# Gated hidden values held in two column halves, with casts, loads and small scale work moved to other beats

### What is the reference?

```python
def _L0_attn_ref(x, w_qkv, w_out, q_gamma, k_gamma):      # x: 4 x 512 x 512, 16 heads of 32
    ...
    q = rmsnorm(q, q_gamma)
    k = rmsnorm(k, k_gamma)
    ...
    q = q * cos + rotate_half(q) * sin
    k = k * cos + rotate_half(k) * sin
    ...
    scores = jnp.einsum('bhqd,bhkd->bhqk', q, k) / np.sqrt(HD)
    scores = jnp.where(mask[None, None, :, :], scores, NEG)
    attn = jax.nn.softmax(scores, axis=-1)
    out = jnp.einsum('bhqk,bhkd->bhqd', attn, v)
    out = out.transpose(0, 2, 1, 3).reshape(b, n, H)
    return jnp.einsum('bnh,hm->bnm', out, w_out)
...
def _L0_ffn_ref(x, wq_gate, s_gate, wq_up, s_up, wq_down, s_down):   # hidden width 1408
    ...
    gate = _qlinear(x, wq_gate, s_gate)
    gate = jax.nn.silu(gate)
    up = _qlinear(x, wq_up, s_up)
    return _qlinear(gate * up, wq_down, s_down)
x = L0_attn_x
xn = _layernorm(x, axis=-1)
s = _L0_attn_ref(xn, ...)
g = _silu(_L0_ffn_ref(xn, ...))
x = x + s * g
```

### Which lines change?

A row block of a batch's hidden values is no longer one tile of 11 x 512 columns: the columns are split in two halves of 256 with buffers of their own, and a half is loaded and split in three pieces of 4, 4 and 3 blocks (six pieces a batch in place of eleven blocks). In the code `v` numbers the pieces: 0 to 2 are the first half of batch 0, 3 to 5 the second, and so on. The beats of loads, splits and down products are new, one down weight block is loaded a beat, and the pieces of batches 2 and 3 are split from the second row tile of a batch in the tail on. The value buffer has three slots for head groups in place of four, which makes the room. In the tail the first two row blocks are loaded ahead of the last group's reciprocals, and the last output projection and its stores come one row tile later. At the start GpSimd makes the rotary tables a beat later and the gate scales four beats later. Some lines that only move tile addresses are left out here.

```diff
-VR = 4
+VR = 3
...
+NW = 2 * P
...
-CHUNKS = ((0, 1, 2), (3, 4, 5), (6, 7, 8), (9, 10))
+CHUNKS = ((0, 4), (4, 8), (8, MT))
+NC = len(CHUNKS)
...
-        ht_l0 = sb("ht_l0", [P, MT, N], F32R)
-        held_b = sb("held_b", [P, AT_XR - 2 * WG - MT * N])
-        ht_h0 = sb("ht_h0", [P, MT, N], F32R)
-        held_c = sb("held_c", [P, AT_CG - AT_XR - MT * N])
-        ht_l1 = sb("ht_l1", [P, MT, N], F32R)
-        held_d = sb("held_d", [P, AT_KST - AT_CG - MT * N])
-        ht_h1 = sb("ht_h1", [P, MT, N], F32R)
+        ht_l0 = sb("ht_l0", [P, MT, NW], F32R)
+        held_k = sb("held_k", [P, WG - MT * NW])
+        ht_l1 = sb("ht_l1", [P, MT, NW], F32R)
+        held_b = sb("held_b", [P, AT_XR - 3 * WG - MT * NW])
+        ht_h0 = sb("ht_h0", [P, MT, NW], F32R)
+        ht_h1 = sb("ht_h1", [P, MT, NW], F32R)
...
-        LOAD_WD = {45: (0, 1), 46: (2, 3), 47: (4, 5), 49: (6, 7), 50: (8, 9), 51: (10,)}
-        LOAD_HF = {53: (0, 1), 54: (2, 3), 55: (4, 5), 57: (6, 7, 8), 58: (9, 10),
-                   60: (11, 12, 13), 61: (14, 15, 16), 62: (17, 18, 19), 63: (20, 21)}
-        CAST_WD = {46: (0,), 47: (1,), 48: (2, 3), 49: (4, 5), 50: (6,), 51: (7,), 52: (8,), 53: (9,), 54: (10,)}
-        SPLIT_HF = {54: (0,), 55: (1,), 56: (2, 3), 57: (4, 5), 58: (6, 7), 59: (8, 9), 60: (10,),
-                    62: (11, 12), 63: (13, 14), 64: (15, 16, 17, 18, 19, 20, 21)}
-        DOWN_AT = {58: ((0, 0, 4),), 59: ((0, 4, 8),), 60: ((0, 8, MT),), 61: ((1, 0, MT),), 62: ((2, 0, MT),)}
-
+        LOAD_WD = {45 + m: m for m in range(MT)}
+        LOAD_HF = {53: (0,), 54: (1,), 55: (2,), 57: (3,), 58: (4,), 59: (5,),
+                   61: (6,), 62: (7,), 63: (8,), 64: (9, 10, 11)}
+        SPLIT_HF = {54: (0,), 55: (1,), 56: (2,), 59: (3,), 60: (4,), 61: (5,), 64: (6, 7)}
+        DOWN_AT = {57: ((0, 0, 4),), 58: ((0, 4, 8),), 59: ((0, 8, MT), (1, 0, 3)), 60: ((1, 3, 8),),
+                   61: ((1, 8, MT), (2, 0, 4)), 62: ((2, 4, 8),), 63: ((2, 8, MT),)}
+        LATE_SPLIT = {0: (8,), 1: (9,), 2: (10,), 3: (11,)}
+        for b in range(2, B):
+            LATE_SPLIT.update({4 * (b - 1) + t: tuple(2 * NC * b + v for v in part)
+                               for t, part in ((1, (0, 1, 2)), (2, (3, 4)), (3, (5,)))})
...
-            def load_hf(b, m):
-                sp.dma_start(hf_raw[b % 2][:, m, :], hf_dram[b, m]).then_inc(hf_in[m], 16)
+            def load_hf(v):
+
+                b, a, (m0, m1) = v // (2 * NC), v // NC % 2, CHUNKS[v % NC]
+                raw = hf_raw[2 * (b % 2) + a][:, m0:m1, :]
+                src = hf_dram[b, m0:m1, :, a * NW:(a + 1) * NW].rearrange("m p n -> p m n")
+                sp.dma_start(raw, src).then_inc(hf_in[v % (2 * NC)], 16)
...
-                for m in LOAD_WD.get(c, ()):
-
+                if c in LOAD_WD:
+
+                    m = LOAD_WD[c]
                     sp.wait_ge(qkv_full, 52 if m < 6 else 56)
                     load_wd(m)
-                for n in LOAD_HF.get(c, ()):
-                    b, m = divmod(n, MT)
-                    if b == 0:
-
-                        sp.wait_ge(qkv_full, 60 if m < 6 else NB)
-                        sp.wait_ge(hf_out[m % 2], 16 * (m // 2 + 1))
+                for v in LOAD_HF.get(c, ()):
+                    if v < 2 * NC:
+
+                        sp.wait_ge(qkv_full, 60 if v < NC else NB)
                     else:
 
                         sp.wait_ge(tk_full, NB)
                         sp.wait_ge(st_full, NOP * 60)
-                        sp.wait_ge(hf_out[n % 2], 16 * (n // 2 + 1))
-                    load_hf(b, m)
+                    for a in range(2):
+                        sp.wait_ge(hf_out[a], 16 * ((MT * (v // (2 * NC) + 1) + 1 - a) // 2))
+                    load_hf(v)
...
+            load_xs(0, 0)
+            load_xs(0, 1)
             den_in(LAST)
             den_back(LAST)
-            for t in range(TB):
-                load_xs(0, t)
+            load_xs(0, 2)
+            load_xs(0, 3)
             for n in range(B * TB):
                 b, t = divmod(n, TB)
                 if t == 0 and 0 < b < B - 1:
 
                     sp.wait_ge(dn_full, 4 * b)
-                    for m in range(MT):
-                        load_hf(b + 1, m)
-                if TB < n <= 2 * TB:
-                    s_store(B - 1, n - TB - 1)
+                    for v in range(2 * NC):
+                        load_hf(2 * NC * (b + 1) + v)
+                if TB + 1 < n <= 2 * TB + 1:
+                    s_store(B - 1, n - TB - 2)
...
+            def gate_scales():
+
                 pool.wait_ge(sc_in, 32)
...
-                if isinstance(r, int) and r == 0 and c == -8:
+                if c == -7:
                     tables()
+                if c == -4:
+                    gate_scales()
...
-            def high(h):
-
-                b, m = divmod(h, MT)
-                if h == 4:
+            def high(v):
+
+                b, a, (m0, m1) = v // (2 * NC), v // NC % 2, CHUNKS[v % NC]
+                if v == NC:
 
                     act.wait_ge(gu_full, HALVES * B)
                     act.wait_ge(qkv_full, NB)
-                if h == MT + 4:
+                if v == 2 * NC:
 
                     act.wait_ge(st_full, NOP * NB)
-                if b > 1 and m == 0:
+                if v == 3 * NC:
+
+                    act.wait_ge(pv_ok, NOP * NB)
+                if b > 1 and v % (2 * NC) == 0:
 
                     act.wait_ge(dn_full, 4 * (b - 1))
-                act.wait_ge(hf_in[m], 16 * (b + 1))
-                act.activation(ht_h[b % 2][:, m, :], hf_raw[b % 2][:, m, :], ACT.Copy).then_inc(hh_ok, 1)
+                s = 2 * (b % 2) + a
+                act.wait_ge(hf_in[v % (2 * NC)], 16 * (b + 1))
+                act.activation(ht_h[s][:, m0:m1, :], hf_raw[s][:, m0:m1, :], ACT.Copy).then_inc(hh_ok, 1)
...
-                for m in CHUNKS[t]:
-                    if 2 * MT <= MT * (b + 1) + m < MT * B:
-                        high(MT * (b + 1) + m)
+                for v in LATE_SPLIT.get(n, ()):
+                    high(v)
                 outer(b, t)
                 if n == 3:
                     o_high(LAST, G - 1)
-                if b == 1:
-                    s_evac(B - 1, t, LATE_PS[t])
+                if TB < n <= 2 * TB:
+                    s_evac(B - 1, n - TB - 1, LATE_PS[n - TB - 1])
...
-            def low(h):
-
-                b, m = divmod(h, MT)
-                dve.wait_ge(hh_ok, h + 1)
-                dve.tensor_tensor(ht_l[b % 2][:, m, :], hf_raw[b % 2][:, m, :],
-                                  ht_h[b % 2][:, m, :].bitcast(F32), ALU.subtract).then_inc(hl_ok, 1)
+            def low(v):
+
+                s, (m0, m1) = 2 * (v // (2 * NC) % 2) + v // NC % 2, CHUNKS[v % NC]
+                dve.wait_ge(hh_ok, v + 1)
+                dve.tensor_tensor(ht_l[s][:, m0:m1, :], hf_raw[s][:, m0:m1, :],
+                                  ht_h[s][:, m0:m1, :].bitcast(F32), ALU.subtract).then_inc(hl_ok, 1)
...
-                for m in CAST_WD.get(c, ()):
-                    wd_weights(m)
-                for h in SPLIT_HF.get(c, ()):
-                    low(h)
+                if c - 1 in LOAD_WD:
+                    wd_weights(LOAD_WD[c - 1])
+                for v in SPLIT_HF.get(c, ()):
+                    low(v)
...
             recip(LAST)
             for n in range(B * TB):
                 b, t = divmod(n, TB)
-                for m in CHUNKS[t]:
-                    if 2 * MT <= MT * (b + 1) + m < MT * B:
-                        low(MT * (b + 1) + m)
+                for v in LATE_SPLIT.get(n, ()):
+                    low(v)
                 scaled(b, t)
...
-                    if t == 0:
-                        pe.wait_ge(hl_ok, MT * b + m + 1)
-                    for h_ in (ht_h[b % 2], ht_l[b % 2]):
-                        op = pe.matmul(DN_PS[t][:], h_[:, m, t * P:(t + 1) * P], wd[:, m, :],
-                                       start=(m == 0 and h_ is ht_h[b % 2]), stop=(m == MT - 1 and h_ is ht_l[b % 2]))
+                    if t % 2 == 0 and m % 4 == 0:
+                        pe.wait_ge(hl_ok, 2 * NC * b + NC * (t // 2) + m // 4 + 1)
+                    s, cols = 2 * (b % 2) + t // 2, slice(t % 2 * P, t % 2 * P + P)
+                    pe.matmul(DN_PS[t][:], ht_h[s][:, m, cols], wd[:, m, :], start=(m == 0), stop=False)
+                    op = pe.matmul(DN_PS[t][:], ht_l[s][:, m, cols], wd[:, m, :], start=False, stop=(m == MT - 1))
...
-                if b == 1:
-                    if t == 0:
+                if TB < n <= 2 * TB:
+                    late = n - TB - 1
+                    if late == 0:
                         wait(pe, tk_ev, NB)
                         wait(pe, mt_ok, B * G)
-                    if t == 1:
+                    if late == 1:
                         pe.wait_ge(p_ok, NOP * NB)
-                    if t == 3:
+                    if late == 3:
                         pe.wait_ge(o_ev, NB)
```

(41 more changed lines are left out.)

### What does the profiler show before the change?

One profiled execution on the slowest core, in us unless ns is written; L12 is line 12 of the kernel. 1 busy time (PEld: TensorE's weight loads), 2 busy tenths in 40 slices (PEclk: granted clock), 3 DMA queues, 4 the chain that ended last, 5 costly groups with the idle time before them and its releaser, 6 DMA issues.

```text
span 740.1 us, 12539 instructions
## 1 busy us (share of the span) xinstructions
PE 667.6 (90%) x3648; PEld 559.3 (76%) x3648; DVE 557.5 (75%) x1387; ACT 448.3 (61%) x1007; POOL 397.6 (54%) x594
## 2 busy tenths in 40 slices
PE   2579999899999999999999999989999768759996
PEld 2568887778888888788888877878888646548885
DVE  2678888998788879988887899879776863555463
ACT  2445666687676667876766678757666844623331
POOL 5444556687565657775655678756565623310000
PEclk9999999999999999999999999999999867879999
DMA  8154443514434332144343321354633132558752
GB/s 308 38 182 147 158 157 101 172 58 131 115 101 115 101 101 74 33 127 122 94 122 95 101 73 48 79 161 124 180 116 120 65 104 62 150 191 296 266 213 100
DMA packets 57074, 94.39 MB, mean 128 GB/s; under 512 B 12336, under 2 KB 13104, under 8 KB 56880
## 3 DMA queue, kind: packets, MB, share of 16 engines
q1 hardware_dynamic: 57008, 93.59, 40.7%
HBM read 59.09 MB, written 25.82 MB: 115 GB/s over the span
## 4 chain that ended last, share of the span: by engine, by line
PE 64%; POOL 11%; DVE 8%; issue 7%; DMA 6%; ACT 2%; SPq 2%; DVEq 0%; POOLq 0%; ACTq 0%
PE bank L1176 17%; PE bank L1073 13%; PE bank L1199 10%; PE bank L1113 7%; PE bank L1152 6%; PE bank L1134 4%; POOL rr L532 4%; PE bank L1098 3%; PE bank L1085 3%; POOL pp L552 2%; DMA wd_raw<-w_down 2%; POOL rb L541 2%; POOL ra L538 2%; DVE pp L866 1%; POOL on L560 1%
## 5 line engine op out<-in xcount | busy, mean ns | idle before, releaser
L552 POOL TENSOR_SCALAR_AFFINE_SELECT pp<-pp 128x256 fp32r<-128x256 f32 x256 | 110.9, 445 | 159.2 <-DVE pp L866 158.9
L888 DVE CUSTOM_DVE_ANT_0 bank<-bank,msk_w 128x128 f32<-128x128 f32 (+3 forms) x256 | 121.1, 508 | 41.9 <-PE bank L1134 41.6
L866 DVE TENSOR_TENSOR pp<-pf,pp 128x512 fp32r<-128x512 f32 (+1 forms) x192 | 132.6, 690 | 17.2 <-ACT pp L657 17.2
L532 POOL TENSOR_TENSOR rr<-ss,half 128x8 f32<-128x8 f32 x64 | 109.4, 1709 | 55.2 <-DVE ss L834 55.2
L656 ACT ACTIVATE pf<-bank 128x512 f32<-128x512 f32 (+1 forms) x192 | 100.8, 525 | 43.0 <-PE bank L1098 36.7
L1073 PE MATMUL bank<-wq,xnt_h 128*128 128x384 f32 x512 | 115.1, 347 | 10.8 <-DVE qn L846 9.4
L1176 PE MATMUL bank<-xnt_h,wgu 128*128 128x512 f32 x352 | 99.2, 403 | 8.3 <-DVE g L916 4.6
L1113 PE MATMUL bank<-pp,va 128*65 128x512 f32 (+3 forms) x512 | 100.8, 316 | 5.7 <-POOL pp L552 4.4
L1073 PEld LDWEIGHTS bank<-wq,xnt_h 128*128 128x128 f32 x512 | 91.3, 194 | 15.0 <-issue 11.5
L657 ACT ACTIVATE pp<-bank 128x512 fp32r<-128x512 f32 (+1 forms) x192 | 101.2, 527 | 0.0
L1176 PE MATMUL bank<-xnt_l,wgu 128*128 128x512 f32 x352 | 96.4, 395 | 0.0
(11 more groups left out here) (78 smaller groups left out, 1174.7 us busy)
## 6 DMA issues: line engine op xcount, KB each, us to landing
wgu<-wg_dram SPq DMA_DIRECT2D x66, 256.0 KB, 3.3
hf_dram<-g SPq DMA_DIRECT2D x44, 256.0 KB, 3.4
hf_raw<-hf_dram SPq DMA_DIRECT2D x44, 256.0 KB, 6.2
wg_dram<-wgu SPq DMA_DIRECT2D x22, 256.0 KB, 3.1
xr<-x SPq DMA_DIRECT2D x16, 256.0 KB, 4.8
stage<-w_gu SPq DMA_DIRECT2D x16, 256.0 KB, 3.5
oh<-oraw SPq DMA_DIRECT2D x64, 64.0 KB, 2.0
ol<-oraw SPq DMA_DIRECT2D x64, 64.0 KB, 2.0
```

The lines of the kernel that those rows point to most:

```text
L532: pool.tensor_tensor(rr[:, s, :], ss[:, s, :], half[:], ALU.pow).then_inc(rr_ok, 1)
L552: op = pool.affine_select(pp[:, :, a:a + P], pp[:, :, a:a + P], [[0, 2], [1, P]], ALU.is_ge, 0.0, base=0, channel_multiplier=-1)
L866: dve.tensor_tensor(pl[:, tile], pf[:, tile], ph[:, tile].bitcast(F32), ALU.subtract).then_inc(pl_ok, 1)
L888: op = dve.tensor_tensor_reduce(bank[:, a * w:(a + 1) * w], bank[:, a * w:(a + 1) * w], msk_w[:, N - w:N], 1.0, -3.0e38, ALU.add, ALU.max, ...
```

### How fast was the old version?

| what | value |
|---|---|
| median of 3 runs | 742.36 us (738.87 to 744.09) |
| the profiled execution's own time | 742.25 us, span 740.1 us |
| TensorE matmuls busy | 667.6 us (90%) |
| VectorE busy | 557.5 us (75%) |
| ScalarE busy | 448.3 us (61%) |
| GpSimd busy | 397.6 us (54%) |
| chain that ended last | PE 64%, POOL 11%, DVE 8%, issue 7%, DMA 6% |

### What was expected?

The prediction took TensorE to bound the middle, 60 to 580 us, with gains only where it waits: 742.4 - 3.5 (start) - 6 (beats 54 to 64) - 9 (tail) + 1.5 (slow pieces) = 725.4 us; predicted 725.5, range 717 to 735.

### Did it help?

Change in run time: -2.7%.

The changed kernel takes 723.16 us (median of 4 runs, 722.01 to 724.02) against 743.23 for the kernel before, measured beside it. The ratio is 0.9733 (95% interval 0.9709 to 0.9758): 2.7% faster, 20.1 us by the medians. The profiled executions have spans of 720.0 and 740.1 us, also 20.1 apart. One execution of one experiment further down was disturbed (919.33 us, where the other three took 725.82 to 731.17); it is left out of the comparison, and so is its profile.

A forecast was written before the change was run, and what follows sets the result against it.

The forecast's parts named there:

- the start: Start of the kernel: later gate scales and tables let the second tile's transposes follow the first projection; 3.5 us gained.
- the tail: End of the kernel: most of TensorE's 8.2 us wait for the last head group's output goes; 9 us gained.
- the middle: Beats 54 to 64: earlier loads and conversions and spread down products remove waits; 6 us gained, clock included.
- something for the filled gaps: Beats 54 to 64: 66 matmuls over seven beats instead of five fill attention-chain gaps; no separate size, within the 6 us.
- clock included: Beats 54 to 64: the 6 us gain was taken to include the clock's effect, with no separate size.
- the beats up to 53: TensorE bounds 60 to 580 us and the change leaves its work there untouched; no gain or loss entered in the sum.
- The step that failed: Tail: two row loads going first was among the moves to remove most of TensorE's 8.2 us wait; no separate size.
- The allowance of 1.5 us for slow pieces: 1.5 us given back for new waits on pieces loaded in 1 KB rows.
- The strongest case for a slower kernel: Slow half-width pieces and wide VectorE conversions make batches 1 to 3 each cost TensorE some 7 us; about 746 us total.

### Why was the prediction right, and where its steps were not?

The forecast was 725.5 us with a range of 717 to 735; the kernel takes 723.16. The direction and the three places of the gain (the start, beats 54 to 64, the tail) were right. Two of the terms were mis-sized, and their errors partly cancelled: the middle won more than forecast and the tail less, so the close hit of the sum is in part luck. The times below that are called "in the trace" come from one profiled execution of each kernel and run from one of ScalarE's copies of a finished value product (each beat has one) to another. Undoing one place at a time in the changed kernel cost 3.6 us for the start, 9.0 for the middle and 5.5 for the tail by the medians, 4.1, 9.4 and 7.7 by the ratios: some 18 to 21 us together, where the change won 20.1.

**The main cause.** The largest part of the 20.1 us lies in beats 54 to 63: 86.02 us in the trace before, 73.04 after, 13.0 us. Its first cause is a conversion on ScalarE that stood in the beat right behind the issue of its load, 5.78 us idle in beat 58. VectorE, which subtracts the high part, stood with it, then TensorE, 3.55 us for the maxima, and a beat later 2.57 us for a low part. Putting these conversions, and the down products that need them, one beat later in the kernel before took it from 742.0 to 736.9 us (ratio 0.9928). Putting the conversions one beat earlier in the changed kernel, so that they meet the load again, cost 5.6 us by the ratio and 3.2 by the medians. The second cause is the placing of the down products, in parts of 3 to 5 weight blocks (two products each) over seven beats instead of all 22 products of a row tile at once in two beats. This one is less sure: undone alone it cost 1.0 to 1.6 us by the runs, not clear of noise, and 4.9 in the trace; undone on top of the early conversions it cost another 3.8 (0.9859 against 0.9808). The two together cost 9.4 us by the ratio, and 10.0 of the 13.0 us in the trace. The other 3.0 us were not undone.

**The middle was mis-sized: 6 us forecast, 13.0 measured in the trace, and 9.4 by the runs that undo conversions and placing.** The forecast added up waits, the 5.78 us stall, which TensorE felt as 3.55, and something for the filled gaps, "clock included". What it left too small was the clock, and the second wait of 2.57 us. TensorE's granted clock in beats 58 to 63 was 0.81 on average: part of the products ran at 1.2 GHz, their down products 0.43 us apart, the others at 2.4 GHz, 0.23 us apart. In the changed kernel it was 1.00 throughout. Of the 15.2 us won from beat 58 on, 5.6 us is idle time, 5.2 us is fifteen products that now lie ahead of the stretch, and 4.5 us is the same work at the higher clock. The cleaner pair is the kernel before with and without its late conversions, with 153 recorded products in each: 4.4 us less idle time came with 3.2 us less busy time, at 0.90 in place of 0.81. The Trainium skill, "TensorE: Matmul & The Clock Gate", section "HAM oscillation — how this bites in real kernels", warns that idle gaps between matmuls cost clock in a kernel as well as the gap itself; this case's traces agree, at 0.81 with 12.2 us of gaps, 0.90 with 7.8 and 1.00 with 6.6. But the clock had fallen to 0.50 already at 588 us, ahead of the stall, with and without the late conversions, so that part isn't the stall's doing.

**What the middle gave back was not foreseen.** Beats 54 to 57 became 2.3 us longer (36.22 to 38.48). The first half of batch 0 is converted in beats 54 to 56, and eight down products were put in beat 57. In two kernels with the same conversions and without those eight products the stretch took 37.42 and 37.15 us; in two more with them, 37.18 and 38.35. So the products cost nothing that stands out from one execution to the next, and about 1 us is left for the conversions and the down weights' casts, which end each beat on the engines that the projections wait for. How it divides wasn't settled. The forecast also put the beats up to 53 at nothing, though casts of the down weights were moved there; the traces can't settle that, as kernels with the same code there took 477.5 to 480.9 us for them and the kernel before 479.05.

**The start was right: 3.5 us forecast, 3.6 measured by the medians and 4.1 by the ratio.** With rotary tables and gate scales put back ahead of the second tile's reciprocal root, and nothing else undone, the kernel took 726.73 us. The one pair of traces seemed to say otherwise: 2.66 us ahead in beat 0, 1.45 by beat 53. Two other kernels with the old start reached beat 0 at 80.6 and 80.8 us, not at 79.2; the profile of the kernel before had been granted 1.00 from 20 to 24 us where they had 0.50.

**The tail: 9 us forecast, less 1.5 for pieces in 1 KB rows.** By the traces the net was 5.7 us. With the tail's old order put back the changed kernel lost 5.5 us by the medians and 7.7 by the ratio, but that kernel also has ScalarE stand 2.98 us for loads that the kernel before had issued earlier, so the traces are the better measure. TensorE's wait for the last head group's output, which was to go for the most part, only fell from 8.2 to 3.4 us. The step that failed is that the output would be ready sooner with two row blocks loaded first. Counted from the last value product's copy, ScalarE makes its high part after 19.71 us in place of 20.11, and nearly all that the wait lost is the one row tile (5.13 us) that the projection was moved back. Fewer conversions brought the reciprocals 2.5 us forward, and the high part no longer stands behind results that wait for row loads, 4.3 us. But from the reciprocals to GpSimd's product with them it took 14.42 us in place of 8.02. Their 8 KB store was issued 2.5 us behind them, as the first row loads now stand ahead of it on SyncE's queue, and took 6.2 us to land in place of 1.4, with three hidden loads and four row loads issued in the 4 us before it. With the old order in the changed kernel it took 1.4 us again. So moving the row loads forward, which the forecast counted as a gain, took back most of what it gave. The same products also still ran slowly: 4.7 us for the twelve behind the wait (650.33 to 654.99 us), 4.98 before. The allowance of 1.5 us for slow pieces, on the other hand, wasn't needed: behind 630 us TensorE waits for no converted piece.

**The strongest case for a slower kernel**, pieces so slow that three batches each make TensorE wait 7 us, did not happen. From 660 to 700 us TensorE was busy for 40.00 of 40 us, while the DMA engines moved 293 GB/s in the first half of that time and 313 in the second.

### What carries over to other kernels?

When an engine with a fixed order shows an idle time that ends with a DMA, look at when the load was issued, and put at least a beat of other work between issue and use, before anything is rebuilt: that alone was worth 5.3 us of 742 here. Count such a stall by the clock as well: compare the granted clock of the stretch with a busy one, since 4.4 us less idle time came with 3.2 us less busy time for the same products. Before moving large loads ahead of a small round trip through DRAM, see who waits for the small one: here the reciprocals came back 6.4 us later. One pair of traces can mislead by 1 to 2 us in each stage, so a stage's worth is read from a run that undoes only that stage.

### What did the runs show of the hardware?

- Halving the rows of the hidden loads from 2 KB to 1 KB cost nothing that shows. The main queue's row of the page, before and then changed:

```profile
q1 hardware_dynamic: 57008, 93.59, 40.7%
```

```profile
q1 hardware_dynamic: 62320, 93.59, 41.4%
```

  For the same bytes the packets' time is 301 us of each engine before (0.407 x 740.1) and 298 after (0.414 x 720.0). The Trainium skill, "DMA: Bandwidth & Descriptors", section "Why small descriptors are slow (HBM only)", gives a fixed overhead of about 3 cycles per packet against one cycle for each 32 bytes. An estimate from that page is 35 cycles (32 + 3) in place of 33.5 (half of 64 + 3) for each KB, 4% more on the hidden loads. These are 11.5 of the 93.6 MB, so that is too little for the two traces to tell.

- The clock granted at the start differs between executions of the same instructions. From 20 to 24 us TensorE was busy 1.09 us in the kernel before and in the changed kernel with only the start put back, and was granted 1.00 in one and 0.50 in the other; the latter finished the value product of beat 0 1.6 us later. In the changed kernel it was granted 0.50 there too, while busy 3.80 of the 4 us, so part of the earlier start was spent at the lower clock.

- The wait for a down weight block on VectorE in beat 50 took 1.7, 2.6 and 3.2 us in the kernel before, the changed one and the changed one with its start put back, though the code there is the same in the last two. The two beats around it took 20.9, 21.5 and 23.4 us.

- The 8 KB store of reciprocals took 6.2 us with seven loads of 256 to 512 KB issued in the 4 us before it, and 1.4 us in the kernel before and in the changed kernel with the old order of the tail.
